# Distance tiles regrouped to outer and middle token columns in a dynamic time warping stage

## The chip, the cores and the metric

One Trainium2 chip, all 8 cores, each running the same program on its own share of the batch. The metric is device microseconds of the slowest core.

## The reference, cut to what matters

The kernel computes four transformer layers. The change lies in the third, whose attention is replaced by an alignment: Euclidean distances between the context rows ("small") and the layer-normed tokens ("large"), a dynamic time warping cost table, a backtrack, and a sum of the aligned rows.

```python
def _pairwise_euclidean(a, b):
    aa = jnp.sum(a * a, axis=-1)[:, None]
    bb = jnp.sum(b * b, axis=-1)[None, :]
    ab = a @ b.T
    return jnp.sqrt(jnp.maximum(aa + bb - 2.0 * ab, 0.0))

def col_step(left, inp):          # one row of the cost table, column by column
    d_ij, up, diag = inp
    r = d_ij + jnp.minimum(jnp.minimum(up, left), diag)
    return (r, r)
```

The table is 256 rows by 256 token columns. x = x + the aligned sum, and the rest of layer 2 and layer 3 follow.

## The kernel before

A core fills the table from both ends at once: direction 0 from the first row and token, direction 1 from the last, 128 rows each. A direction has 16 lanes of 16 token columns; a lane is one partition, and lane k runs two rows behind lane k - 1, so the table takes 128 + 30 = 158 wavefront steps on VectorE, each a minimum, a one-column shuffle and a scan, all dependent. Distances are made in two tiles of 128 tokens (tokens on partitions, rows of both directions on the free axis): a matmul, the tokens' squared norms as a scalar per partition, then a square root as exp(-0.5 ln d) with one refinement on VectorE. Each lane's 16 x 128 block is then moved by one transfer into the skewed table, direction 0 from SyncE's queue and direction 1 from ScalarE's, and the wavefront waits for the lanes in groups (SKEW). Direction 1 begins with the last tokens, direction 0 with the first.

Of the kernel before, what the change touches and what calls it, by code (L numbers as in the profile page):

```python
# [17 lines left out]
ACT = mybir.ActivationFunctionType  # L18
AX = mybir.AxisListType

P = 128
NB, S, D = 4, 256, 128
NCORES = 8
T = S // P
# [17 lines left out]
K = 16  # L42
# [22 lines left out]
def build(nc, x, ctxm, ctx2, mask1, mask3, w, out):  # L65
    with ExitStack() as ctx:
        def sb(name, shape, dt=F32):
            return ctx.enter_context(nc.sbuf_tensor(name, shape, dt))

        def sem(name):  # L70
            return ctx.enter_context(nc.semaphore(name))

        bank = [ctx.enter_context(nc.psum_tensor(f"bank{i}", [P, 512], F32)) for i in range(8)]
        bS, bT, bO, bLN, bY = bank[0:2], bank[2:4], bank[4:6], bank[6], bank[7]
# [5 lines left out]
        xnT = sb("xnT", [P, S])  # L80
# [33 lines left out]
        at = [0, 0]  # L114

        def take(n):
# [26 lines left out]
        sqc = sb("sqc", [P, NDIR * HR])  # L143
        m2c = sb("m2c", [P, NDIR * HR])
        sqx = sb("sqx", [P, T * D])
        dnat = sb("dnat", [P, T * NDIR * HR])
        best = sb("best", [Q, 2, BW])

# [21 lines left out]
        sums = sb("sums", [P, H * T])  # L170
# [30 lines left out]
            f1_sh_gu f1_sh_gelu f1_sh_hid f1_gath f1_xg f1_gu f1_gelu f1_hs f1_hT f1_hid  # L201
            f1_wT f1_wTc f1_down f1_eout f1_y
            f2_logit f2_exp f2_coef f2_cT f2_cTc f2_up f2_hidA f2_hidD f2_down f2_acc f2_y
            half_ready bias3_ready x_out f2_diff rows_ready xf_ready sqx_ready
            d_full d_pos d_ln d_inv d_done best_ready
            tables_set pads_set dpad_set
            forward seg_in seg_last span_ready seg_full looked on_ready on_turned
# [3 lines left out]
        for a in ("a0", "a1", "a3"):  # L211
            names += [f"{a}_{n}" for n in "scores nmax exp pt ptA ptD pv rsum rfull rinv norm".split()]
        names += ["a1_q", "a3_q"]
        SKEW = [(0, 1), (1, 3), (3, 6), (6, 11), (11, K)]
        names += [f"skew{n}" for n in range(len(SKEW))]
        sm_ = {n: sem(n) for n in names}
        dve_chain, pool_chain = sem("dve_chain"), sem("pool_chain")
# [24 lines left out]
        def v3(ap, c):  # L242
            return ap.rearrange("p (a c) -> p a c", c=c)
# [39 lines left out]
        def ln_pool(pool, n):  # L283
            nt = LN_TILES[n]
            pool.wait_ge(sm_["var_ready"], n + 1)
            pool.tensor_tensor(rstd[:, 0:nt], ve[:, 0:nt], neghalf[:, 0:nt],  # L286
                               ALU.pow).then_inc(sm_["rstd_ready"], 1)

        def keep_warm(pe, bk, n):


            for _ in range(n):
                pe.matmul(bk[:, 0:P], ident[:, :], ident[:, :], start=True, stop=True)  # L293
# [755 lines left out]
        d2, dinv = probsT[:, :, :].rearrange("p a b -> p (a b)"), logit[:, :, :].rearrange("p a b -> p (a b)")  # L1049
        dtmp = cx[:, 0:T * NDIR * HR]  # L1050
        DT = NDIR * HR
# [11 lines left out]
        def dist_pe(pe):  # L1063
            nt = LN_TILES[4]
            keep_warm(pe, bT[1], 11)
            pe.wait_ge(sm_["rows_ready"], 1)
            for t in range(nt):
                pe.matmul(bS[t][:, 0:DT], ones[:, 0:P], sqc[:, :], start=True, stop=False)
            for t in range(nt):
                pe.wait_ge(sm_["xn_ready"], sum(LN_TILES[:4]) + t + 1)  # L1070
                pe.transpose((bLN, bY)[t][:, 0:P], xn[:, t * D:(t + 1) * D], ident[:, :]).then_inc(sm_["xnT_full"], 1)
            for t in range(nt):
                pe.wait_ge(sm_["xf_ready"], t + 1)
                pe.matmul(bS[t][:, 0:DT], xnT[:, t * P:(t + 1) * P], m2c[:, :], start=False,
                          stop=True).then_inc(sm_["d_full"], 1)

        def dist_act(act):

            act.preload_act_table_set("natural_log_exp_and_others")
            for t in range(T):  # L1080
                act.wait_ge(sm_["xn_ready"], sum(LN_TILES[:4]) + t + 1)
                act.activation(sqx[:, t * D:(t + 1) * D], xn[:, t * D:(t + 1) * D], ACT.Square,
                               accum_out=sums[:, t:t + 1]).then_inc(sm_["sqx_ready"], 1)
            for t in range(T):
                act.wait_ge(sm_["d_pos"], t + 1)
                act.activation(dinv[:, t * DT:(t + 1) * DT], d2[:, t * DT:(t + 1) * DT], ACT.Ln,
                               bias=tiny[:, :]).then_inc(sm_["d_ln"], 1)
            for t in range(T):
                y = dinv[:, t * DT:(t + 1) * DT]
                act.wait_ge(sm_["d_ln"], t + 1)  # L1090
                act.activation(y, y, ACT.Exp, scale=-0.5).then_inc(sm_["d_inv"], 1)

        def dist_dve(dve, link):
            ln_dve(dve, link, 4)
            for t in range(T):
                dve.wait_ge(sm_["xnT_full"], XNT4 + t)
                dve.tensor_copy(xnT[:, t * P:(t + 1) * P], (bLN, bY)[t][:, 0:P]).then_inc(sm_["xf_ready"], 1)
            for t in range(T):

                dve.wait_ge(sm_["sqx_ready"], t + 1)  # L1100
                dve.wait_ge(sm_["d_full"], t + 1)
                dve.tensor_scalar(d2[:, t * DT:(t + 1) * DT], bS[t][:, 0:DT], sums[:, t:t + 1], 0.0,
                                  ALU.add, ALU.max).then_inc(sm_["d_pos"], 1)

            for t in range(T):
                a, y, r = (v[:, t * DT:(t + 1) * DT] for v in (d2, dinv, dtmp))
                dve.wait_ge(sm_["d_inv"], t + 1)
                link(dve.tensor_tensor(r, a, y, ALU.mult))
                link(dve.scalar_tensor_tensor(out=a, in0=r, scalar=-0.5, in1=y, op0=ALU.mult, op1=ALU.mult))
                dve.scalar_tensor_tensor(out=dnat[:, t * DT:(t + 1) * DT], in0=a, scalar=1.5, in1=r, op0=ALU.add,  # L1110
                                         op1=ALU.mult).then_inc(sm_["d_done"], 1)
# [17 lines left out]
        def skew(eng, d):  # L1129

            eng.wait_ge(sm_["dpad_set"], 1)
            planes = dskew.rearrange("p (c s) -> p c s", s=STEPS)
            for n, (lo, hi) in enumerate(SKEW):
                for k in range(lo, hi):
                    j = (K - 1 - k if d else k) * W
                    t, r = j // P, j % P
                    eng.wait_ge(sm_["d_done"], t + 1)
                    cols = planes[d * LANES + k:d * LANES + k + 1, 1:BW, LAG * k:LAG * k + HR]
                    eng.dma_start(cols[:, ::-1, :] if d else cols,  # L1139
                                  dnat[r:r + W, t * DT + d * HR:t * DT + (d + 1) * HR]).then_inc(sm_[f"skew{n}"], 16)  # L1140

        def forward_dve(dve):
# [5 lines left out]
            for s in range(STEPS):  # L1148
                for n, (lo, hi) in enumerate(SKEW):
                    if s == LAG * lo:  # L1150
# [252 lines left out]
        def bias3_pool(pool):  # L1403

            pool.wait_ge(sm_["f1_wone"], 1)
            pool.tensor_scalar(bias3[:, :], m3[:, :], 0.0, BIG, ALU.is_equal, ALU.mult) \
                .then_inc(sm_["bias3_ready"], 1)
# [239 lines left out]
        @block.gpsimd  # L1647
        def _(pool):
            link = Chain(pool, pool_chain)
            pool.memset(ident[:, :], 0.0).then_inc(sm_["ident_zero"], 1)  # L1650
            pool.memset(ones[:, :], 1.0).then_inc(sm_["consts"], 1)
            pool.memset(neghalf[:, :], -0.5).then_inc(sm_["consts"], 1)
            pool.wait_ge(sm_["ident_zero"], 1)
            pool.affine_select(out=ident[:, :], in_=ident[:, :], compare_op=ALU.not_equal, fill=1.0, base=0,
                               pattern=[[-1, P]], channel_multiplier=1).then_inc(sm_["consts"], 1)
            pool.memset(tiny[:, :], 1e-30).then_inc(sm_["consts"], 1)
            pool.wait_ge(sm_["consts"], CONSTS)
            pool.tensor_copy(identb[:, :], ident[:, :]).then_inc(sm_["consts"], 1)

            for n in range(2):  # L1660
                ln_pool(pool, n)
            pool.wait_ge(sm_["x_done"], 1)
            pool.memset(V[:, 0:1024], 0.0).then_inc(sm_["v_zero"], 1)
            ln_pool(pool, 2)
            pool.wait_ge(sm_["ld_l1"], 16 * 6)
            pool.wait_ge(sm_["p1_dve"], 2)
            att_pool(pool, "a1", H)
            ln_pool(pool, 3)
            pool.wait_ge(sm_["ld_late"], 16 * LATE)
            tables_pool(pool)  # L1670
            bias3_pool(pool)
            ln_pool(pool, 4)
            pool.wait_ge(sm_["x_done"], 4)
            half_pool(pool, link)
            ln_pool(pool, 5)
            ln_pool(pool, 6)
            pool.wait_ge(sm_["p3_dve"], 1)
            att_pool(pool, "a3", 0)
            ln_pool(pool, 7)
# [171 lines left out]
```

## Time and profile before

| | before |
|---|---|
| median of 3 runs (lowest, highest) | 341.0 us (340.07, 341.26) |
| the profiled execution's own time | 340.51 us |
| its span, slowest core (all cores) | 338.7 us (335.6 to 338.7) |
| VectorE busy | 211.7 us, 62% of the span |
| TensorE matmul busy | 232.3 us, 69% |
| wavefront minimum, x158 | 26.6 us busy, 168 ns each |
| wavefront scan, x158 | 29.2 us busy, 185 ns each |
| wavefront shuffle, x156 | 22.3 us busy, 143 ns each |
| TensorE idle across the wavefront | 68.0 us in one piece |
| transfers into the skewed table | 32, 8 KB each, about 1.8 us from issue to landing |

The page shows shares of the whole span; the distances and the wavefront are its stretch from about 170 to 248 us. A timeline row gives the start, the length, engine, line, operation, output and inputs, and in brackets how long the engine had been idle and what ended that. For a queue (SPq, ACTq) it gives the stretch in which it issued the transfers counted at its end.

### The profile page before, as it was taken

What the parts mean: (1) busy time and instruction counts of PE and PEld (TensorE: products, weight loads), DVE (VectorE), ACT (ScalarE), POOL (GpSimd) and SP (SyncE); (2) the same over time, 40 slices, a digit from 0 to 9 for tenths busy, and PEclk for the clock granted to TensorE, in tenths of its full rate; (3) what the DMA queues carried; (4) which work ended last, traced back from release to release, by engine and by line L of the source; (5) the groups of instructions that cost most, each with busy time, mean ns of one, the idle gap of its engine ahead of it and who ended that gap; (6) DMA issues with size and microseconds to landing.
All of it is one profiled execution on the core that took longest, in us unless ns stands there. A gap on an engine that the chain in (4) does not pass through costs nothing.

```text
span 338.7 us, 5222 instructions; the slowest of 8 cores (335.6 to 338.7 us)
## 1 busy us (share of the span) xinstructions
PE 232.3 (69%) x1653; PEld 186.9 (55%) x1653; DVE 211.7 (62%) x1119; ACT 97.4 (29%) x289; POOL 26.2 (8%) x64
## 2 busy tenths in 40 slices
PE   5999999999999999798860000000260569899971
PEld 4856669799999777495750000000250239799750
DVE  0366753555343566455456899999999887543654
ACT  0457850522221687632320400000000001231660
POOL 1000001000001720011011000000000000002400
PEclk9999999999999999999995555555585558999996
DMA  7999999500003920000001000000100000000000
GB/s 171 278 350 266 271 315 328 126 0 2 0 2 110 307 82 0 2 3 0 2 2 26 7 1 0 1 0 3 25 17 0 2 1 0 2 0 2 0 3 8
DMA packets 12894, 22.97 MB, mean 68 GB/s; under 512 B 3833, under 2 KB 6529, under 8 KB 12482
## 3 DMA queue, kind: packets, MB, share of 16 engines
q1 hardware_dynamic: 12354, 22.50, 22.2%
q8 instruction: 13, 0.21, 0.2%
q10 hardware_dynamic: 512, 0.13, 0.2%
q14 instruction: 15, 0.12, 0.1%
HBM read 21.96 MB, written 0.07 MB: 65 GB/s over the span
## 4 chain that ended last, share of the span: by engine, by line
PE 51%; DVE 31%; issue 8%; ACT 4%; DMA 2%; POOL 2%; ACTq 2%; POOLq 0%; DVEq 0%; SPq 0%
PE bank L293 8%; PE bank L688 7%; DVE arena L1164 7%; DVE best L1160 6%; PE bank L353 6%; DVE best L1154 5%; PE bank L674 4%; PE bank L369 4%; DVE arena L1335 3%; PE bank L565 3%; PE bank L1426 2%; PE bank L391 2%; ACT probs L446 2%; PE bank L1437 2%; ACTq L1139 2%
## 5 line engine op out<-in xcount | busy, mean ns | idle before, releaser
L293 PE MATMUL bank<-ident 128*128 128x128 f32 x324 | 46.5, 302 | 69.7 <-DVE arena L1164 68.0
L293 PEld LDWEIGHTS bank<-ident 128*128 128x128 f32 x324 | 43.6, 215 | 71.0 <-issue 68.4
L1154 DVE TENSOR_TENSOR best<-arena 64x16 f32<-64x16 f32 x158 | 26.6, 168 | 9.2 <-DMA arena<-dnat 3.4
L353 PE MATMUL bank<-work 128*128 128x256 f32 (+1 forms) x160 | 31.8, 391 | 0.1
L688 PE MATMUL bank<-xnT,arena 128*128 128x256 f32 x128 | 29.1, 381 | 0.6 <-DVE work L753 0.6
L1164 DVE TENSOR_TENSOR_SCAN arena<-best,arena 64x17 f32<-64x17 f32 x158 | 29.2, 185 | 0.1
L446 ACT ACTIVATE probs<-logit,nmx 128x256 f32<-128x256 f32 x48 | 24.0, 501 | 16.4 <-DVE nmx L487 16.4
L286 POOL TENSOR_TENSOR rstd<-ve,neghalf 128x2 f32<-128x2 f32 (+1 forms) x8 | 5.2, 646 | 273.8 <-DVE ve L277 273.8
L353 PEld LDWEIGHTS bank<-work 128*128 128x128 f32 (+1 forms) x160 | 23.0, 188 | 5.8 <-issue 2.9
L688 PEld LDWEIGHTS bank<-xnT,arena 128*128 128x128 f32 x128 | 23.7, 190 | 3.9 <-DVE work L753 1.0
L369 PE MATMUL bank<-ident,probs 128*128 128x128 f32 x160 | 22.6, 278 | 3.3 <-ACT probsT L456 1.7
L369 PEld LDWEIGHTS bank<-ident,probs 128*128 128x128 f32 x160 | 17.7, 141 | 9.7 <-ACT probs L446 7.8
L1160 DVE STREAM_SHUFFLE best<-arena 64x1 f32<-64x1 f32 x156 | 22.3, 143 | 0.0
L753 DVE TENSOR_TENSOR work<-probs,bank 128x512 f32<-128x512 f32 x16 | 11.0, 687 | 17.6 <-ACT probs L708 17.4
L1322 PE MATMUL bank<-arena 64*64 64x256 bf16 x31 | 9.2, 417 | 17.0 <-DVE arena L1306 11.9
L487 DVE CUSTOM_DVE_ANT_0 logit<-bank,dmask 128x256 f32<-128x256 f32 x32 | 11.8, 422 | 10.3 <-DVEq L228 5.6
L1277 ACT COPY logit<-bank 32x256 f32<-32x256 f32 x1 | 0.4, 362 | 60.7 <-PE bank L1268 60.7
L708 ACT ACTIVATE probs<-bank 128x512 f32<-128x512 f32 x16 | 9.6, 597 | 26.6 <-PE bank L688 26.6
L446 ACT ACTIVATE probs<-bank,nmx 128x256 f32<-128x256 f32 x32 | 15.0, 480 | 7.2 <-DVE nmx L476 6.5
L1335 DVE SCALAR_TENSOR_TENSOR arena<-arena,bank 64x256 bf16<-64x256 bf16 x31 | 14.6, 472 | 3.0 <-PE bank L1322 0.9
L551 POOL TENSOR_TENSOR work<-work,hmask 128x256 f32<-128x256 f32 (+1 forms) x32 | 15.1, 506 | 13.1 <-PE bank L353 6.5
L1322 PEld LDWEIGHTS bank<-arena 64*64 64x64 bf16 x31 | 3.3, 144 | 23.0 <-issue 12.3
(284 smaller groups left out, 389.6 us busy)
## 6 DMA issues: line engine op xcount, KB each, us to landing
arena<-w_g SPq DMA_DIRECT2D x1, 2176.0 KB, 12.7
arena<-w_u SPq DMA_DIRECT2D x1, 2176.0 KB, 19.4
arena<-w_d SPq DMA_DIRECT2D x1, 2176.0 KB, 23.0
arena<-w_w SPq DMA_DIRECT2D x1, 2048.0 KB, 17.1
arena<-w_gate SPq DMA_DIRECT2D x1, 1792.0 KB, 13.0
arena<-w_up SPq DMA_DIRECT2D x1, 1792.0 KB, 17.5
arena<-w_wk SPq DMA_DIRECT2D x1, 512.0 KB, 5.6
arena<-w_wq SPq DMA_DIRECT2D x1, 512.0 KB, 8.2
```

The costliest lines, as they stand in the source:

```text
L293: pe.matmul(bk[:, 0:P], ident[:, :], ident[:, :], start=True, stop=True)
L353: last = pe.matmul(scores_at[u % 4][:, n * S:(n + 1) * S], qh, kh, start=True, stop=True)
L369: last = pe.transpose(bT[g % 2][:, (m * 2 + n) * P:(m * 2 + n + 1) * P], probs[:, g % 2, n * S + m * P:n * S + (m + 1) * P], ident[:, :])
L446: last = act.activation(probs[:, u % 2, lo:hi], src, ACT.Exp, bias=nmx[:, 2 * u + n:2 * u + n + 1], scale=1.0 if wide else -1.0, accum_out ...
L551: pool.tensor_tensor(qz[:, o:o + qw], qT[:, 0:qw], hmask[:, masks + h:masks + h + 1].to_broadcast([P, qw]), ALU.mult).then_inc(sm_[a + "_q ...
L674: last = pe.matmul(bO[e % 2][:, t * D:(t + 1) * D], hid[:, (e % 2) * 1024 + c * S + t * P:(e % 2) * 1024 + c * S + (t + 1) * P], f0d[:, (e ...
L688: last = pe.matmul(bk[n % 2][:, c * S:(c + 1) * S], wt[:, o:o + P], xnT[:, :], start=True, stop=True)
L1154: dve.tensor_tensor(best[:, s % 2, 1:BW], cost3[:, s, 1:BW], cost3[:, s, 0:W], ALU.min).then_inc(sm_["best_ready"], 1)
L1160: dve.stream_shuffle(best[:, (s + LAG - 1) % 2, 0:1], cost3[:, s, W:BW], [LANES - 1, *range(LANES - 1)]).then_inc(sm_["best_ready"], 1)
L1164: dve.tensor_tensor_scan(cost3[:, s + 1, :], best[:, s % 2, :], dskew[:, s:s + W * STEPS + 1:STEPS], FAR, ALU.min, ALU.add).then_inc(sm_[" ...
L1322: pe.matmul(table_at(n), pick[:, s * Q:(s + 1) * Q], span_r[:, (SR - 1) % 2, 1:1 + S], start=True, stop=True) \
L1335: dve.scalar_tensor_tensor(out=hit, in0=own, scalar=jseg[:, s:s + 1], in1=table_at(n), op0=ALU.is_equal, op1=ALU.mult, accum_out=jseg[:, s ...
```

## The change

Tile 0 now holds tokens 0 to 63 and 192 to 255, tile 1 tokens 64 to 191. The transposed tokens are copied into `xends` in that order, two 64-column pieces per copy; the squared norms are brought to the same order by four GpSimd copies into `bb`. Both matmuls wait for both copies. ScalarE does logarithm and exponential tile by tile. Outer lanes (0 to 3 of each direction) are in tile 0 together with the last four, the middle eight in tile 1. The wavefront waits for seven groups of lanes.

```diff
+        bb = sb("bb", [P, T])
+        xends = sb("xends", [P, T * P])
...
-        SKEW = [(0, 1), (1, 3), (3, 6), (6, 11), (11, K)]
+        SKEW = [(0, 1), (1, 2), (2, 4), (4, 6), (6, 8), (8, 12), (12, K)]
...
             for t in range(nt):
-                pe.wait_ge(sm_["xf_ready"], t + 1)
-                pe.matmul(bS[t][:, 0:DT], xnT[:, t * P:(t + 1) * P], m2c[:, :], start=False,
+                pe.wait_ge(sm_["xf_ready"], T)
+                pe.matmul(bS[t][:, 0:DT], xends[:, t * P:(t + 1) * P], m2c[:, :], start=False,
                           stop=True).then_inc(sm_["d_full"], 1)
+
+        def dist_pool(pool):
+
+            pool.wait_ge(sm_["sqx_ready"], T)
+            for t in range(T):
+                for h in range(2):
+                    r = slice(h * P // 2, (h + 1) * P // 2)
+                    pool.tensor_copy(bb[r, t:t + 1], sums[r, (t + h) % T:(t + h) % T + 1]).then_inc(sm_["bb_ready"], 1)
...
             for t in range(T):
+                y = dinv[:, t * DT:(t + 1) * DT]
                 act.wait_ge(sm_["d_pos"], t + 1)
-                act.activation(dinv[:, t * DT:(t + 1) * DT], d2[:, t * DT:(t + 1) * DT], ACT.Ln,
+                act.activation(y, d2[:, t * DT:(t + 1) * DT], ACT.Ln,
                                bias=tiny[:, :]).then_inc(sm_["d_ln"], 1)
-            for t in range(T):
-                y = dinv[:, t * DT:(t + 1) * DT]
                 act.wait_ge(sm_["d_ln"], t + 1)
                 act.activation(y, y, ACT.Exp, scale=-0.5).then_inc(sm_["d_inv"], 1)
...
                 dve.wait_ge(sm_["xnT_full"], XNT4 + t)
-                dve.tensor_copy(xnT[:, t * P:(t + 1) * P], (bLN, bY)[t][:, 0:P]).then_inc(sm_["xf_ready"], 1)
+                at = v3(xends[:, :], P // 2)
+                dve.tensor_copy(at[:, 2:0:-1] if t else at[:, 0:4:3], v3((bLN, bY)[t][:, 0:P], P // 2)) \
+                    .then_inc(sm_["xf_ready"], 1)
             for t in range(T):
 
-                dve.wait_ge(sm_["sqx_ready"], t + 1)
+                dve.wait_ge(sm_["bb_ready"], T * (t + 1))
                 dve.wait_ge(sm_["d_full"], t + 1)
-                dve.tensor_scalar(d2[:, t * DT:(t + 1) * DT], bS[t][:, 0:DT], sums[:, t:t + 1], 0.0,
+                dve.tensor_scalar(d2[:, t * DT:(t + 1) * DT], bS[t][:, 0:DT], bb[:, t:t + 1], 0.0,
                                   ALU.add, ALU.max).then_inc(sm_["d_pos"], 1)
...
                     j = (K - 1 - k if d else k) * W
-                    t, r = j // P, j % P
+                    t, r = int(P // 2 <= j < S - P // 2), j % P
                     eng.wait_ge(sm_["d_done"], t + 1)
...
             ln_pool(pool, 4)
+            dist_pool(pool)
             pool.wait_ge(sm_["x_done"], 4)
```

## Rows read from the trace of the kernel before

**Rows 1.** Timeline, end of the distances: start us, us, engine, operation, count, idle before.
```profile
174.27 0.71 ACT L1091 ACTIVATE logit<-logit 128x256 f32<-128x256 f32 x2
...
176.13 9.86 SPq L1139 DMA_DIRECT2D arena<-dnat  x16
...
177.39 10.13 ACTq L1139 DMA_DIRECT2D arena<-dnat  x16
...
179.67 0.17 DVE L1154 TENSOR_TENSOR best<-arena 64x16 f32<-64x16 f32 x1 [2.36 <-DMA arena<-dnat]
```

**Rows 2.** Timeline, the wavefront steps before which VectorE sat idle (steps 2, 6, 12, 22).
```profile
180.66 0.17 DVE L1154 TENSOR_TENSOR best<-arena 64x16 f32<-64x16 f32 x1 [0.18 <-DMA arena<-dnat]
...
182.69 0.17 DVE L1154 TENSOR_TENSOR best<-arena 64x16 f32<-64x16 f32 x1 [0.37 <-DMA arena<-dnat]
...
185.67 0.17 DVE L1154 TENSOR_TENSOR best<-arena 64x16 f32<-64x16 f32 x1 [0.49 <-DMA arena<-dnat]
...
190.32 0.17 DVE L1154 TENSOR_TENSOR best<-arena 64x16 f32<-64x16 f32 x1 [0.46 <-DVE arena L1164]
```

More of the change, by code:

```diff
@@ L203, in build @@
             f2_logit f2_exp f2_coef f2_cT f2_cTc f2_up f2_hidA f2_hidD f2_down f2_acc f2_y
-            half_ready bias3_ready x_out f2_diff rows_ready xf_ready sqx_ready
+            half_ready bias3_ready x_out f2_diff rows_ready xf_ready sqx_ready bb_ready
             d_full d_pos d_ln d_inv d_done best_ready
```

## The prediction

> Where the change acts the kernel is bound by one serial chain: layer norm, transpose, distance matmul, logarithm and exponential, three VectorE steps per tile, transfers into the skewed table, then 158 dependent wavefront steps on VectorE, after which everything else waits. Whatever the chain gains before the first step, and in stalls between steps, comes off the end.
>
> Before, lane 0 of the reversed direction needs the second distance tile, so ScalarE's first transfer goes out at 177.39, while SyncE's, which needs the first tile alone, goes out at 176.13 [rows 1]. The first step runs 2.28 us after ScalarE's issue. With the outer columns in tile 0 both queues can issue at about 176.1: 1.26 us earlier. Each queue then has four outer lanes at 10.13 / 16 = 0.63 us each, by which time the middle tile is refined.
>
> What is added: both transposed copies must be there before the first matmul (some 0.3 us, an estimate from the spacing of those copies), and four tiny GpSimd copies, hidden behind transpose and matmul. Against it, the first exponential no longer queues behind the second logarithm; it started at 174.27 and should start there still. I call it even, so tile 0 ends at 176.1 again.
>
> The waits inside the wavefront idle VectorE for 0.18, 0.37 and 0.49 us where the lanes land late, and 0.46 us at the fourth, whose lanes had landed [rows 2]. A step takes (190.32 - 185.67 - 0.46) / 10 = 0.42 us, two steps per lane 0.84 us, against 0.63 us per issue. The smaller groups need their last lane never more than about 0.2 us ahead of the pace counted from the first step, and the rows of before had that much slack. So the first three, 1.04 us, should vanish and the 0.46 us stay. Sum: 1.26 + 1.04 = 2.3 us, nearly all of it on the path; allowing a little for the uncertain terms, 338.9 us.
>
> The strongest way to the other side is that a wait in the wavefront costs about 0.45 us even when its lanes have landed, as the fourth did: six of them take 2.7 us instead of 1.5 us, which eats the early start, and the time is 340.9 us.
>
> I predict 338.9 us, range 337.9 to 340.6; faster by over 0.3% 0.74, within 0.3% 0.22, slower 0.04.

## The result and the profile after

| | before | after |
|---|---|---|
| median | 341.0 us (340.07 to 342.4, 20 runs) | 339.62 us (338.53 to 357.62, 20 runs) |
| ratio to before, 95% interval | | 0.9955 [0.9945, 0.9965] |
| spans of the profiled execution | 335.6 to 338.7 us | 335.3 to 337.9 us |

The kernel is faster by 1.5 us by the ratio (0.0045 x 341.0; the interval makes it 1.2 to 1.9). Executions in which some cores ran at a lower granted clock and took far longer, here the one of 357.62 us, are left out of the ratios.

The first fence is the page of the changed kernel: the costliest groups of TensorE's keep-warm matmuls (matmuls of an identity matrix whose result is not used, queued ahead of real work) and of the wavefront (busy, mean ns of one | idle before them).

```profile
L295 PE MATMUL bank<-ident 128*128 128x128 f32 x324 | 47.9, 308 | 67.7 <-DVE arena L1175 66.0
...
L1165 DVE TENSOR_TENSOR best<-arena 64x16 f32<-64x16 f32 x158 | 26.8, 170 | 7.0 <-DMA arena<-dnat 1.2
L1175 DVE TENSOR_TENSOR_SCAN arena<-best,arena 64x17 f32<-64x17 f32 x158 | 29.5, 187 | 0.1
```

The idle time that ends in a transfer into the table is 1.2 us, all of it ahead of the first step. The minimum and the scan cost a little more than before (168 and 185 ns), and so do the keep-warm matmuls (46.5 us busy before). All three small increases will matter.

The timeline of the changed kernel answers to [rows 1] and [rows 2]. Its slowest core is core 2, where the variance of the layer norm is written at 169.76 us; on the core of the rows of before that was at 169.45. Times are compared from that event. The two rows, of the changed kernel and of before:

```profile
169.76 0.17 DVE L279 TENSOR_SCALAR ve<-mv 128x2 f32<-128x2 f32 x1
169.45 0.17 DVE L277 TENSOR_SCALAR ve<-mv 128x2 f32<-128x2 f32 x1
```

The changed kernel, core 2, from there on:

```profile
172.06 0.49 DVE L1107 COPY xends<-bank 128x128 f32<-128x128 f32 x2 [0.69 <-PE bank L1073]
...
174.47 0.42 ACT L1100 ACTIVATE logit<-logit 128x256 f32<-128x256 f32 x1
...
176.34 4.40 SPq L1150 DMA_DIRECT2D arena<-dnat  x7
176.35 4.71 ACTq L1150 DMA_DIRECT2D arena<-dnat  x7
...
177.58 0.96 POOL L1408 MEMSET work<- 128x1024 f32 x1 [4.51 <-DVE dnat L1121]
178.61 0.40 POOL L1410 TENSOR_TENSOR rwide<-xb,pack 128x128 f32<-128x128 f32 x1
178.68 0.36 DVE L1165 TENSOR_TENSOR best<-arena 64x16 f32<-64x16 f32 x1 [1.16 <-DMA arena<-dnat]
178.97 0.40 POOL L1411 TENSOR_TENSOR rwide<-xb,pack 128x128 f32<-128x128 f32 x1
179.07 0.34 DVE L1175 TENSOR_TENSOR_SCAN arena<-best,arena 64x17 f32<-64x17 f32 x1
179.44 0.49 POOL L1412 TENSOR_TENSOR xh<-rwide 128x128 f32<-128x128 f32 x1
179.44 0.17 DVE L1165 TENSOR_TENSOR best<-arena 64x16 f32<-64x16 f32 x1
```

Both queues issue at 176.35, 6.6 us after the variance; before, ScalarE's did so after 7.9 us. The first step starts 8.92 us after the variance, before 10.22. But it now starts beside GpSimd's three operations on the token halves, and its minimum and scan take 0.36 and 0.34 us, where the steps without such company take 0.17 and 0.18. Before, on core 3, the last of the three was over when the first step started at 179.67:

```profile
179.11 0.45 POOL L1401 TENSOR_TENSOR xh<-rwide 128x128 f32<-128x128 f32 x1
```

Three marks, taken in the same way from all 8 cores, carry the rest (means in us; the runs in the later rows are told below). "Ends" is the first operation after the wavefront, "rise" TensorE's second rise of the granted clock from 0.50 to 1.00 after the variance, "tail" from the wavefront's end to the end of the core's span.

| kernel | first step after variance | wavefront, first to last step | ends after variance | rise after variance | tail | variance to end |
|---|---|---|---|---|---|---|
| before | 10.25 | 67.81 | 78.55 | 112.1 | 90.70 | 169.25 |
| after | 8.90 | 67.20 | 76.59 | 112.1 (7 cores; 109.6 on one) | 91.38 | 167.97 |
| seven groups alone | 10.24 | 66.75 | 77.48 | 112.1 | 91.06 | 168.54 |
| regrouped tiles, old five groups | 8.89 | 67.91 | 77.29 | 112.3 | 91.23 | 168.52 |
| after, GpSimd moved | 8.90 | 66.82 | 76.22 | 111.9 (6 cores; 109.3 on two) | 91.31 | 167.52 |
| after, fewer keep-warm | 8.90 | 67.26 | 76.64 | 112.1 | 90.74 | 167.39 |

So the wavefront ends 1.96 us earlier (1.35 by its start, 0.61 by its length), and 0.68 us of that is lost again in the tail; 1.28 us is left, beside 1.2 to 1.9 us by the clock of the runs.

Where the tail grows shows in the timeline around the last keep-warm matmuls (L293, in the changed kernel L295) and the first expansion matmul (L1375, L1386), TensorE's next real work. The first row is the wavefront's end. Core 2 of before:

```profile
246.60 0.43 DVE L1223 TENSOR_TENSOR probs<-arena,pack 64x272 f32<-64x272 f32 x1
...
276.80 5.29 PE L293 MATMUL bank<-ident 128*128 128x128 f32 x32
...
282.02 1.00 PE L1375 MATMUL bank<-cseg,arena 32*128 32x128 f32 x8
```

Core 2 of after:

```profile
246.35 0.43 DVE L1234 TENSOR_TENSOR probs<-arena,pack 64x272 f32<-64x272 f32 x1
...
276.54 6.43 PE L295 MATMUL bank<-ident 128*128 128x128 f32 x32
...
282.90 0.72 PE L1386 MATMUL bank<-cseg,arena 32*128 32x128 f32 x8
```

And the same stretch in windows of one us (stretch, its length, busy us and records of TensorE, its weight load, VectorE, ScalarE and GpSimd, the granted clock, DMA share, GB/s), core 2 of before, then core 2 of after:

```profile
279.00:280.00 1.00, 1.00 (x7) 1.00 (x7) 0.86 (x5) 0.00 (x0) 0.00 (x0) 0.56 0.00 0
280.00:281.00 1.00, 1.00 (x11) 1.00 (x11) 0.93 (x6) 0.00 (x0) 0.00 (x0) 1.00 0.00 0
```

```profile
281.00:282.00 1.00, 1.00 (x6) 1.00 (x6) 1.00 (x3) 0.40 (x1) 0.00 (x0) 0.50 0.00 0
282.00:283.00 1.00, 1.00 (x11) 0.88 (x9) 1.00 (x5) 0.22 (x2) 0.00 (x0) 1.00 0.00 0
```

The same 16 keep-warm matmuls (32 records) take 6.43 us instead of 5.29, because more of them run at the clock of 0.50: 6 or 7 records fit into one us there, 11 at 1.00. The clock rises 35.65 us after the wavefront's end instead of 33.28, and the expansion starts 36.55 us after it instead of 35.42.

### The profile page after: what moved, and what is told of

Same layout as the page of the kernel before. It is cut to its first block, busy times and chain, and to the rows that moved or that the text cites. A ratio compares the mean times of both kernels' runs of the same rounds, so it can differ in the third digit from the quotient of the medians.

```text
span 337.9 us, 5228 instructions; the slowest of 8 cores (335.3 to 337.9 us)
## 1 busy us (share of the span) xinstructions
PE 233.2 (69%) x1653; PEld 188.1 (56%) x1653; DVE 212.2 (63%) x1119; ACT 97.6 (29%) x289; POOL 27.0 (8%) x68
## 4 chain that ended last, share of the span: by engine, by line
PE 51%; DVE 32%; issue 8%; ACT 4%; DMA 3%; POOL 2%; POOLq 0%; DVEq 0%; SPq 0%; ACTq 0%
PE bank L295 8%; DVE arena L1175 7%; PE bank L690 7%; DVE best L1171 6%; PE bank L355 6%; DVE best L1165 5%; PE bank L676 4%; PE bank L371 4%; DVE arena L1346 3%; PE bank L567 3%; PE bank L1437 2%; PE bank L393 2%; ACT probs L448 2%; PE bank L1448 2%; DMA arena<-w_wk 2%
## 5 line engine op out<-in xcount | busy, mean ns | idle before, releaser
L295 PE MATMUL bank<-ident 128*128 128x128 f32 x324 | 47.9, 308 | 67.7 <-DVE arena L1175 66.0
L295 PEld LDWEIGHTS bank<-ident 128*128 128x128 f32 x324 | 45.0, 221 | 69.0 <-issue 66.4
```

## The experiments

### Seven groups alone

```diff
-        SKEW = [(0, 1), (1, 3), (3, 6), (6, 11), (11, K)]
+        SKEW = [(0, 1), (1, 2), (2, 4), (4, 6), (6, 8), (8, 12), (12, K)]
```

> The kernel before with nothing changed but the grouping of the waits in the wavefront, seven groups in place of five. If the lanes came late only because each wait covered too many of them, the pauses before steps 2, 6, 12 and 22 (0.57, 0.76, 0.87 and 0.85 us from step to step on the slowest core of before, against 0.42) become 0.49 us each, the step-to-step time that the changed kernel shows at a satisfied wait, so the wavefront's first to last step takes about 66.7 instead of 67.7 us, and starts as late as before. The wavefront then ends 0.9 us earlier; if TensorE's clock rises at the same time as before whatever the wavefront does, about 0.4 us of it is given back after it, and the time is about 340.4 us. The rival is that single lanes are late however they are grouped: then pauses of over 0.1 us stay and the wavefront takes over 67.2 us.

Measured: 340.56 us, ratio 0.9976 [0.9961, 0.999], that is 0.8 us less. On every core the pauses are 0.49 or 0.50 us at steps 2, 4, 8, 12, 16 and 24 and nowhere else, as two rows of its timeline (core 3, steps 1 and 2) show:

```profile
180.12 0.17 DVE L1154 TENSOR_TENSOR best<-arena 64x16 f32<-64x16 f32 x1
180.61 0.17 DVE L1154 TENSOR_TENSOR best<-arena 64x16 f32<-64x16 f32 x1
```

A wait that finds its lanes landed costs 0.49 - 0.42 = 0.07 us. The wavefront takes 66.75 us and ends 1.07 us earlier; 0.36 us of it is lost in the tail. No lane is late by itself: the rival falls.

### Regrouped tiles with the old five groups

```diff
-        SKEW = [(0, 1), (1, 2), (2, 4), (4, 6), (6, 8), (8, 12), (12, K)]
+        SKEW = [(0, 1), (1, 3), (3, 6), (6, 11), (11, K)]
```

> The changed kernel with the old five groups, so that of the change only the regrouped tiles and the earlier issue are left. The first step should still start 1.3 us earlier than before (8.9 us after the variance is written, against 10.2), and the pauses before steps 2, 6, 12 and 22 come back with 1.4 us over the normal pace, beside the slower first steps, so the wavefront takes about 68.1 us and ends about 0.9 us earlier than before. Time about 340.2 us. If instead the fourth pause (step 22, whose lanes had landed in the kernel before) is a matter of where the instructions lie and not of the group, it does not come back and the wavefront takes about 67.7 us.

Measured: 340.68 us, ratio 0.9981 [0.9966, 0.9996], 0.65 us less than before. The first step starts 1.36 us earlier, as in the full change. Its timeline (core 1) has two pauses left:

```profile
184.87 0.17 DVE L1165 TENSOR_TENSOR best<-arena 64x16 f32<-64x16 f32 x1 [0.44 <-DMA arena<-dnat]
...
189.52 0.17 DVE L1165 TENSOR_TENSOR best<-arena 64x16 f32<-64x16 f32 x1 [0.46 <-DVE arena L1175]
```

Step 6 is down to a satisfied wait (0.49 to 0.50 us), which fits the slower first steps having given those lanes time. Step 12 is still late (0.83 to 1.03 us), and step 22 takes 0.84 us, though its last lane had landed 1.5 us before it started. Since the old groups also put back the number of waits ahead of step 22, this run does not tell the group from the place; the last two runs do. The wavefront ends 1.26 us earlier, more than the 0.9 expected, and 0.53 us is lost in the tail. Each half of the change gives about half of the gain; the full one has them both but for what they cost in the tail.

### GpSimd's three operations moved

```diff
-            pool.wait_ge(sm_["d_done"], T)
-            pool.memset(V[:, 0:1024], 0.0).then_inc(sm_["v_zero"], 1)
+            pool.wait_ge(sm_["bb_ready"], 2 * T)
             a, b = rwide[:, 0, 0:D], rwide[:, 0, D:2 * D]
...
             pool.tensor_tensor(xh[:, :], a, b, ALU.add).then_inc(sm_["half_ready"], 1)
+            pool.wait_ge(sm_["d_done"], T)
+            pool.memset(V[:, 0:1024], 0.0).then_inc(sm_["v_zero"], 1)
```

> The changed kernel with GpSimd's three 128x128 operations on the token halves moved ahead of its wait for the distances and of its memset, so that none of them runs beside the wavefront's first steps. Theory: in the changed kernel these operations make the first minimum and two scans of the wavefront take 0.34 to 0.40 us instead of 0.17 to 0.19, since the wavefront now starts before GpSimd is done; moved, the first two step-to-step times fall from 0.76 and 0.64 to 0.42 and 0.49 us and the wavefront from 67.2 to 66.7 us. At the end 0.2 to 0.5 us is left of it (339.2 us), less where the distances' VectorE steps are now slowed instead. Rival: the first steps are slow because transfers land beside them; then their times stay as they are.

Measured: 339.07 us, ratio 0.9947 [0.9927, 0.9968]; against the full change's 0.9955 no difference that these intervals resolve. The trace does. Its timeline, core 3:

```profile
173.22 0.40 POOL L1409 TENSOR_TENSOR rwide<-xb,pack 128x128 f32<-128x128 f32 x1
...
178.71 0.17 DVE L1165 TENSOR_TENSOR best<-arena 64x16 f32<-64x16 f32 x1 [1.12 <-DMA arena<-dnat]
178.91 0.19 DVE L1175 TENSOR_TENSOR_SCAN arena<-best,arena 64x17 f32<-64x17 f32 x1
179.13 0.17 DVE L1165 TENSOR_TENSOR best<-arena 64x16 f32<-64x16 f32 x1
...
180.62 0.17 DVE L1165 TENSOR_TENSOR best<-arena 64x16 f32<-64x16 f32 x1 [0.19 <-DMA arena<-dnat]
```

With the same transfers landing, the first minimum and scan are back at 0.17 and 0.19 us and the first two steps at 0.42 and 0.49: the slow first steps were GpSimd's company, and the rival falls. The distances before them are not slowed (the first step is where it was). The wavefront is 0.38 us shorter, less than the 0.5 expected, in part since step 4 now comes before its lanes and waits 0.07 us longer. On two cores the clock rose at 109.3 us, and there the tail was 90.68 and 90.71 us; on the other six it was 91.27 to 91.76.

### Fewer keep-warm matmuls

```diff
         def expand_pe(pe):

-            keep_warm(pe, bO[0], 12)
+            keep_warm(pe, bO[0], 8)
```

> The changed kernel with 8 instead of 12 keep-warm matmuls ahead of the wait for the last lookup. Theory: the changed kernel's wavefront ends 1.8 us earlier, but TensorE's granted clock rises from 0.50 to 1.00 when it did before, so these matmuls run at the low clock for longer (5.3 us before, 6.4 us after for the 16 of them) and hold back the first expansion matmul, which starts 36.6 instead of 35.4 us after the wavefront's end. With four fewer, it should start at 35.4 us again, the stretch from the wavefront's end to the end of the program take 90.7 instead of 91.5 us, and the time be about 338.8 us. Rival: the clock rises later because of what TensorE does itself; then with fewer matmuls it rises later still, and nothing or less than 0.2 us is gained.

Measured: 339.16 us, ratio 0.9938 [0.9918, 0.9958]. Its timeline, core 2, where the wavefront ends at 245.52:

```profile
275.71 5.36 PE L295 MATMUL bank<-ident 128*128 128x128 f32 x24
281.00 0.94 PE L1386 MATMUL bank<-cseg,arena 32*128 32x128 f32 x8
```

The clock still rises 35.0 to 36.2 us after the wavefront's end (112.1 us after the variance, as in before and after), so it was not delayed further by four matmuls less. The expansion starts 35.48 us after the wavefront's end again, the tail is 90.74 us, and from the variance to the end it is 167.39 us against 167.97. The tail's loss was TensorE's queue of keep-warm matmuls at the low clock. The ratios (0.9938 and 0.9955) lean the same way but overlap.

### The wait ahead of step 22 in two halves

The kernel before, with the lanes of direction 1 in the last group counted on a semaphore of their own:

```diff
...
-                        dve.wait_ge(sm_[f"skew{n}"], 16 * NDIR * (hi - lo))
+                        dve.wait_ge(sm_[f"skew{n}"], 16 * (1 if n == 4 else NDIR) * (hi - lo))
+                        if n == 4:
+                            dve.wait_ge(sm_["skew4b"], 16 * (hi - lo))
```

> The kernel before, but the wait ahead of step 22, for lanes 11 to 15 of both directions by one semaphore (160 counts), is replaced by two waits on two semaphores of 80 counts each, one per direction; the lanes, the moment and the transfers are the same. If the size of the awaited count or the mixing of two queues on one semaphore made the pause of 0.85 us before step 22 (the lanes had landed), it falls to 0.49 to 0.56 us; the pause before step 12, whose wait is left as it is, stays at 0.87 to 1.06 us. If the pause comes from where the instruction lies in VectorE's stream, it stays at 0.85 us or more, since everything ahead of step 22 is unchanged.

Measured, one execution: 342.83 us beside 341.56 for before, which says little; the trace, core 3:

```profile
184.93 0.17 DVE L1156 TENSOR_TENSOR best<-arena 64x16 f32<-64x16 f32 x1 [0.49 <-DMA arena<-dnat]
...
188.73 0.17 DVE L1156 TENSOR_TENSOR best<-arena 64x16 f32<-64x16 f32 x1
189.60 0.17 DVE L1156 TENSOR_TENSOR best<-arena 64x16 f32<-64x16 f32 x1 [0.49 <-DVE arena L1166]
```

The pause stays (0.87 or 0.88 us on every core). Neither the count nor the two queues on one semaphore make it.

### Two more waits, long satisfied

The kernel before, with

```diff
+                if s in (4, 16):
+                    dve.wait_ge(sm_["skew0"], 16 * NDIR)
                 if s:
                     dve.wait_ge(sm_["forward"], s)
```

> The kernel before with two more waits in the wavefront, ahead of steps 4 and 16, each on the first group's semaphore, which is long reached, so they hold nothing back and only move the instructions behind them by one and by two places. The groups are those of before. Each should cost 0.07 us (0.49 us from step to step). If the pause of 0.85 us before step 22 comes from the place of the instruction in VectorE's stream, it goes or moves to another step; if it comes from the group of five lanes awaited there, it stays at 0.85 us.

Measured, one execution: 341.5 us beside 341.56. Its timeline, core 3, steps 21 and 22:

```profile
190.22 0.17 DVE L1156 TENSOR_TENSOR best<-arena 64x16 f32<-64x16 f32 x1
190.71 0.17 DVE L1156 TENSOR_TENSOR best<-arena 64x16 f32<-64x16 f32 x1
```

The wait ahead of step 22 is the same as before, for the same lanes, and step 21 to 22 takes 0.49 to 0.50 us on every core, though two waits more stand ahead of it. The wavefront is 0.27 us shorter on core 3 (67.41 against 67.68). The pause of 0.85 us hung on the place of the instructions in VectorE's stream, by a wait more or less, and not on the moment: step 21 starts 20.02 to 20.35 us after the variance in the kernel before, with the pause, and 20.09 to 20.43 us here, without it.

The traces show one thing more that goes with the pause. Around step 20 each has two transfers of 8 KB in its instruction queue (q14 in the DMA views). In the three kernels with the pause (before, the split wait, the regrouped tiles with the old groups) they start 1.7 to 2.4 us apart on all 24 cores, the second in step 23 or 24, after the pause. In the five without it they start at most 0.6 us apart on all 40 cores, the second in step 22 or earlier. The trace does not say for which engine they are, and none runs during the pause itself, so they do not show what VectorE waited for.

## Why the prediction was right, and where it was not

The forecast was 338.9 us, 2.1 us less than before, with 337.9 to 340.6 as range; measured were 339.62 us and a ratio that makes 1.2 to 1.9 us. The direction and its main cause held, the size was too large by about a third (2.1 against 1.5 us).

The main cause of the gain is that the wavefront, a chain of 158 dependent steps that everything later waits for, starts and runs earlier: it starts 1.35 us earlier, counted from the writing of the layer norm's variance as all times here, since ScalarE's queue no longer waits for the second distance tile, and runs 0.61 us shorter, since its waits cover fewer lanes (a lane is the block of the table that one partition works on, filled by one transfer) and since a pause of another kind went, told below. Together it ends 1.96 us earlier, of which 0.68 us is lost again in the tail, the stretch from the wavefront's end to the end of the program. With the groups alone changed the kernel took 340.56 us (ratio 0.9976), with the tiles regrouped under the old groups 340.68 us (0.9981), with both 339.62 us (0.9955).

- The early issue of ScalarE's transfers, now from the first distance tile, was forecast at 1.26 us and measured at 1.35. The added steps ahead of it, both transposed copies before the first matmul and four GpSimd copies, were called even with the earlier first exponential. They were: the first logarithm starts 4.17 us after the variance instead of 3.98, the exponential 4.71 instead of 4.82, and SyncE's first transfer, which needed the first tile alone already, goes out after 6.58 us instead of 6.68.
- That the three pauses for late lanes, forecast at 1.04 us, would vanish under smaller groups held. With seven groups alone every one of them fell to 0.49 us from step to step against a normal 0.42; the difference, 0.07 us, is the price of a wait whose lanes have landed. The forecast left that price out; six such waits are 0.4 us. The stated way to a slower kernel, that every such wait costs 0.45 us, fell with the same number.
- The fourth pause, ahead of step 22 of the wavefront, was forecast to stay, and it went. It was no matter of lanes: in the kernel before it made that step 0.85 us long; with the wait ahead of the step split over two semaphores the step took 0.87 us, with two long satisfied waits put in elsewhere ahead of it 0.49 us. So 0.36 us of the shorter wavefront (0.85 - 0.49) came with the shift of the instructions and not with what the groups are meant for. With the groups alone changed the wavefront was 1.06 us shorter, close to the 1.04 forecast, but that is luck: the price left out (0.4 us) and the pause that went (0.36 us) nearly cancel. The Trainium skill, page "Runtime: NRT & Kernel Launch", section "Instruction fetch mechanics", says that an engine's instructions are fetched in blocks while it runs, and that crossing a block's bound is mostly hidden. That would fit a pause that hangs on the place, and in every kernel with the pause one of two instruction transfers near it came later (1.7 to 2.4 us after the other, against at most 0.6 us without the pause); no run here shows that such a fetch was what VectorE waited for.
- What failed is the step "nearly all of it on the path": the sum counted only what the change takes away, and not what an earlier wavefront would meet. It put 2.3 us on the path; at the wavefront's end 1.96 us were there, at the program's end 1.28. First, GpSimd. Its three 128x128 operations ran before the first step and now run beside it: the first two steps take 0.76 to 0.81 and 0.64 us instead of 0.42 and 0.57 to 0.72. With those operations moved ahead of GpSimd's wait for the distances, the steps took 0.42 and 0.49 us, and the wavefront 66.82 instead of 67.20 us. The Trainium skill, page "SBUF — State Buffer", section "Who interferes with whom", says that a VectorE instruction with two SBUF inputs contends with a GpSimd instruction that reads SBUF, and calls the port pair that the two engines share an exclusive lock. The trace agrees: minimum and scan, which have two inputs, went from 0.17 and 0.18 us to 0.36 and 0.34, each ending 0.03 to 0.05 us after the GpSimd operation beside it, while the shuffle with one input stayed at 0.14 us. The second minimum stayed at 0.17; it started together with GpSimd's third operation and not behind it.
- Second, TensorE's clock. After the wavefront it stands at 0.50, the lower of its two levels (1.2 of 2.4 GHz): TensorE had idled through most of the wavefront, run a short burst at its end, idled for 12 us more and then run 31 small lookup matmuls. Its rise back to 1.00 came 112.1 us after the variance in both kernels (in the changed one on 7 of 8 cores), though the wavefront ends 1.96 us earlier in one of them. Sixteen keep-warm matmuls, whose results are not used, stand there ahead of TensorE's next real work, the expansion; they came 2 us earlier too, ran at the low clock for longer (6.43 us for the sixteen against 5.29) and held the expansion back. The tail grew from 90.70 to 91.38 us. On the one core whose clock rose at 109.6 us the tail was 90.66. With four keep-warm matmuls fewer the clock rose at 112.1 us again, and the tail was 90.74 us and the stretch from variance to end 0.58 us shorter. So the loss is shown to be those matmuls at the low clock; what decides the moment of the rise, and why it did not move with the work, stays open.

## What to carry to other kernels

When a serial chain is started earlier, look at what its old start was clear of: here another engine's operations, now beside the chain's first steps, cost 0.38 us and TensorE's low clock 0.68. Waits should cover only what the next step needs as long as a satisfied wait is cheaper (0.07 us here) than the lateness it removes. And keep-warm work on the path is only free while it fits into its gap at the low clock.

## What the runs showed of the hardware that was not expected

- TensorE's clock rose after the wavefront at 112.1 us after the variance (mean over cores) in the kernel before, in the changed one (7 cores) and in that with fewer keep-warm matmuls, and at 111.9 to 112.5 us in the other five (6 cores of the one with GpSimd's operations moved), while the wavefront's end lay anywhere from 76.2 to 78.6 us. Three single cores, one of the changed kernel and two of the one with GpSimd's operations moved, lay 2.5 to 2.9 us sooner, and one with the old groups 1.4 us later. A gain ahead of such a rise was passed on only in part.
- A pause of 0.36 us over a satisfied wait, the same on all 8 cores to 0.01 us, was there or not with one or two waits more ahead of it in VectorE's stream.
- VectorE's first minimum beside a GpSimd operation with SBUF inputs took 0.36 to 0.40 us instead of 0.17, and on every core it ended 0.03 us after that operation.
